# Router of two batches moved from TensorE to GpSimd and VectorE, and one bias row added by VectorE

**Profiler page.** How to read it: one execution, slowest core, us unless ns; L and a number is a source line. 1 busy time by engine, 2 the same in 40 slices (tenths; PEclk the granted TensorE clock), 3 DMA queues, 4 the chain that set the end, 5 groups by cost and what they waited for, 6 DMA issues and landing times.

```text
span 137.4 us, 2335 instructions
## 1 busy us (share of the span) xinstructions
PE 133.8 (97%) x749; PEld 113.7 (83%) x749; DVE 92.9 (68%) x224; ACT 82.8 (60%) x171; POOL 99.3 (72%) x102
## 2 busy tenths in 40 slices
PE   7999999999999999999999999999999999999992
PEld 7665898998999899978987888888878888889991
DVE  1678893949973959148857687996946657386552
ACT  3327886593869367994256849836556365654650
POOL 2609999999799969599964946688678566656560
PEclk9999999999999999999999999999999999999999
DMA  4999499069100400520000821000006102000002
GB/s 128 275 332 409 121 340 382 26 192 321 45 5 2 153 0 5 149 80 0 0 0 7 321 92 44 2 0 0 0 7 246 62 0 76 0 0 5 0 0 76
DMA packets 7811, 13.41 MB, mean 98 GB/s; under 512 B 724, under 2 KB 4344, under 8 KB 7544
## 3 DMA queue, kind: packets, MB, share of 16 engines
q1 hardware_dynamic: 7800, 13.27, 28.6%
HBM read 12.73 MB, written 0.54 MB: 97 GB/s over the span
## 4 chain that ended last, share of the span: by engine, by line
PE 94%; ACT 2%; DVE 1%; issue 1%
PE scores L1142 11%; PE scores L1144 11%; PE scores L1143 11%; PE side L1167 8%; PE side L1142 7%; PE side L1144 7%; PE side L1143 7%; PE side L1254 7%; PE scores L1223 3%; PE scores L1224 3%; PE scores L1228 3%; PE side L1318 2%; PE side L1179 2%; PE scores L1195 2%; PE side L1265 1%
## 5 line engine op out<-in xcount | busy, mean ns | idle before, releaser
L530 POOL TENSOR_TENSOR probsT_lo<-probs,probsT_hi 128x512 fp32r<-128x512 f32 x20 | 25.7, 1283 | 13.7 <-ACT probsT_hi L689 13.7
L1142 PE MATMUL scores<-xn2T_hi,w_hi 128*128 128x512 f32 (+1 forms) x64 | 25.4, 396 | 0.0
L1144 PE MATMUL scores<-xn2T_hi,w_lo 128*128 128x512 f32 (+1 forms) x64 | 24.4, 381 | 0.0
L1143 PE MATMUL scores<-xn2T_lo,w_hi 128*128 128x512 f32 (+1 forms) x64 | 24.4, 381 | 0.0
L1037 DVE TENSOR_TENSOR probs<-scores,probs 128x512 f32<-128x512 f32 x20 | 13.8, 691 | 12.2 <-ACT probs L683 7.2
L689 ACT ACTIVATE probsT_hi<-probs 128x512 fp32r<-128x512 f32 x20 | 12.7, 634 | 15.5 <-DVE probs L1037 15.5
L530 POOL TENSOR_TENSOR probsT_lo<-ctx_sb,probsT_hi 128x512 fp32r<-128x512 f32 x10 | 13.5, 1346 | 7.7 <-ACT probsT_hi L689 7.7
L683 ACT ACTIVATE probs<-scores 128x512 f32<-128x512 f32 x31 | 18.1, 587 | 0.8 <-PE scores L1144 0.8
L1167 PE MATMUL side<-ident,probs 128*128 128x128 f32 (+1 forms) x104 | 14.1, 273 | 0.3 <-DVE probsT_lo L843 0.3
L1144 PEld LDWEIGHTS scores<-xn2T_hi,w_lo 128*128 128x128 f32 x64 | 12.0, 188 | 2.5
L584 ACT ACTIVATE probs<-scores,neg_max 128x577 f32<-128x577 f32 (+1 forms) x13 | 11.8, 915 | 3.7 <-DVE neg_max L797 3.7
(11 more groups left out here) (198 smaller groups left out, 334.4 us busy)
## 6 DMA issues: line engine op xcount, KB each, us to landing
w_raw<-in_w_dram SPq DMA_DIRECT2D x12, 256.0 KB, 2.9
ctx_sb<-in_ctx_dram SPq DMA_DIRECT2D x4, 512.0 KB, 6.7
ctx_sb<-gates_scratch SPq DMA_DIRECT2D x2, 1024.0 KB, 4.6
ctxT_raw<-in_ctxT_dram SPq DMA_DIRECT2D x3, 512.0 KB, 3.8
ctx_sb<-in_ctx_dram SPq DMA_DIRECT2D x4, 256.0 KB
ctxT_raw<-in_ctxT_dram SPq DMA_DIRECT2D x3, 289.0 KB, 4.2
x<-in_ctxT_dram SPq DMA_DIRECT2D x2, 256.0 KB, 4.4
out_dram<-x_sb SPq DMA_DIRECT2D x4, 128.0 KB, 1.7
```

What stands on the lines that cost most here:

```text
L530: nc.gpsimd.tensor_tensor(h_lo[:, n % 3, :], h_f[n % 3], h_hi[:, n % 3, :].bitcast(F32), ALU.subtract).then_inc(hl_done, 1)
L1142: nc.tensor.matmul(dst, lhs_hi, rhs_hi, start=first, stop=False)
L1143: nc.tensor.matmul(dst, lhs_hi, rhs_lo, start=False, stop=False)
L1144: return nc.tensor.matmul(dst, lhs_lo, rhs_hi, start=False, stop=last)
```

**Starting point.**

| what | value |
|---|---|
| median of 3 runs | 139.28 us (139.09 to 139.38) |
| the profiled execution | 139.18 us, span 137.4 us |
| granted TensorE clock over the span | 1.00 |
| PE busy | 133.8 us (97%), 749 matmuls |
| DVE busy | 92.9 us (68%) |
| ACT busy | 82.8 us (60%) |
| POOL busy | 99.3 us (72%) |
| chain that ended last | PE 94%, ACT 2%, DVE 1%, issue 1% |

**Computes.**

```python
def _L0_xattn_ref(k, v, q, Wk, Wv, bv, Wq, bq, Wo, bo):
    ...
    vp = jnp.einsum('bsd,ed->bse', v, Wv) + bv
    ...
    ctx = jnp.einsum('bqk,bkd->bqd', probs, vp)
    return jnp.einsum('bqd,ed->bqe', ctx, Wo) + bo

def _L0_ffn_ref(x, router_w, router_b, w1, w3, w2):
    B, S, D, F, E, K = (4, 256, 128, 512, 4, 2)
    ...
    logits = xf @ router_w + router_b
    probs = jax.nn.softmax(logits, axis=-1)
    top_p, top_i = jax.lax.top_k(probs, K)
    top_p = top_p / jnp.sum(top_p, axis=-1, keepdims=True)
    gates = jnp.zeros((T, e), xf.dtype).at[jnp.arange(T)[:, None], top_i].add(top_p)
    h = jax.nn.silu(jnp.einsum('td,edf->etf', xf, w1)) * jnp.einsum('td,edf->etf', xf, w3)
    expert_out = jnp.einsum('etf,efd->etd', h, w2)
    out = jnp.einsum('te,etd->td', gates, expert_out)
    return out.reshape(b, s, d)

x = x + _L0_xattn_ref(ctx_1024, ctx_1024, _layernorm(x, axis=-1), ...)
x = x + _L0_ffn_ref(_layernorm(x, axis=-1), ...)
```

**Change tried.** The router's logits of batches 2 and 3 are no longer made by `fill_logits` on TensorE. The router's weights, transposed, are loaded on all 128 rows (into the storage of the raw context, 256 KB by DMA). GpSimd multiplies each of the batch's two token tiles by them (`router_product`, 128 x 4 x 128 elements, behind `low` of units 3 and 4, and of 8 and 9). VectorE sums 128 x 1024 products by row and adds the router's bias (`sum_products`, behind unit 7 and unit 12). Some small steps move by a unit. In the early part, bo is no longer multiplied by a row of ones on TensorE: it lies on all rows, and VectorE adds it while it takes the bv product out of PSUM, which ScalarE did before.

```diff
-        ones_row = sb("ones_row", [1, P])
...
-        wv_sb, woT, bo_sb = small_sb[:, 0:D], small_sb[:, D:2 * D], small_sb[0:1, 2 * D:3 * D]
+        wv_sb, woT, bo_sb = small_sb[:, 0:D], small_sb[:, D:2 * D], small_sb[:, 2 * D:3 * D]
...
+        router_rows = ctxT_raw[:, 0:E * D].rearrange("p (e d) -> p e d", d=D)
+        router_products = ctxT_raw[:, E * D:E * D + NJ * E * D].rearrange("p (j e d) -> p j e d", e=E, d=D)
...
-        late = {2: [("logits", 2), ("attn", 3)], 3: [("gates", 0)], 7: [("xn2T", 3)], 9: [("logits", 3)],
+        late = {2: [("attn", 3)], 3: [("gates", 0)], 8: [("xn2T", 3)],
                 16: [("gates", 1)], 20: [("x2T", 0), ("x2T", 1)], 26: [("x2T", 2), ("x2T", 3)]}
...
+            sp.wait_ge(ctxT_split, 2 * (B - 1))
+            sp.dma_start(router_rows, router.rearrange("(o e) d -> o e d", o=1).broadcast_to([P, E, D])).then_inc(router_loaded, 16)
             spread_gates(0)
...
+            def router_product(b, j):
+                pool.wait_ge(router_loaded, 16)
+                pool.wait_ge(xn2_ready, NJ * b + j + 1)
+                if b == B - 1:
+                    pool.wait_ge(products_summed, 1)
+                nc.gpsimd.tensor_tensor(router_products[:, j], router_rows,
+                                        xn2[:, j, :].rearrange("p (o d) -> p o d", o=1).broadcast_to([P, E, D]),
+                                        ALU.mult).then_inc(products_ready, 1)
...
             for n in range(2, UNITS):
                 if n == 5:
                     rstd_of(1, var2_ready, rstd2_ready, B)
-                if n == 12:
+                if n == 13:
                     gate_exp(1)
                 if n == 18:
                     whole_x()
                 if n not in LOW_ON_DVE:
                     low(n)
+                if n in (3, 4):
+                    router_product(B - 2, n - 3)
+                if n in (8, 9):
+                    router_product(B - 1, n - 8)
...
-                    take(("out_bias",))
-                    copy(out_bias[:, :], bank(("out_bias",))[:, 0:D], ("out_bias",))
...
+            def take_out_bias():
+                s = ("out_bias",)
+                dve.wait_ge(filled, place[s] + 1)
+                nc.vector.tensor_tensor(out_bias[:, :], bank(s)[:, 0:D], bo_sb, ALU.add).then_inc(dve_took, 1)
...
+            def sum_products(b):
+                dve.wait_ge(products_ready, NJ * (b - 1))
+                lg = logits[:, NJ * b:NJ * (b + 1), :]
+                nc.vector.tensor_reduce(lg, router_products, AXX, ALU.add).then_inc(products_summed, 1)
+                dve.wait_ge(products_summed, b - 1)
+                then(nc.vector.tensor_tensor(lg, lg, rb_sb.rearrange("p (o e) -> p o e", o=1).broadcast_to([P, NJ, E]), ALU.add))
...
                 if n == 2:
                     make_gates(0)
-                    take_logits(2)
...
-                if n == 5:
+                if n == 6:
+                    dve.wait_ge(products_ready, NJ)
                     ln2(3)
-                if n == 8:
+                if n == 7:
+                    sum_products(2)
+                if n == 9:
                     xn2T_low(3)
-                if n == 11:
-                    take_logits(3)
+                if n == 12:
+                    sum_products(3)
                     shift_logits(1)
-                if n == 12:
+                if n == 13:
                     compare_logits(1)
-                if n == 13:
+                if n == 14:
                     rank_experts(1)
...
-                    pe.wait_ge(consts_ready, CONSTS)
-                    fill_product(("out_bias",), (bv_sb.broadcast_to([P, P]), woT), (ones_row[:, :], bo_sb))
+                    fill_product(("out_bias",), (bv_sb.broadcast_to([P, P]), woT))
...
-    small[0, 2 * D:3 * D] = inputs["L0_xattn_bo"]
+    small[:, 2 * D:3 * D] = inputs["L0_xattn_bo"]
```

More of the change, by code:

```diff
@@ L19, with xattn_moe_program @@
 AXX = mybir.AxisListType.X
-def xattn_moe_program(nc, x, ctx, ctxT, front, small, w1, w3, w2, out):
+def xattn_moe_program(nc, x, ctx, ctxT, front, small, router, w1, w3, w2, out):
     B, S, D = x.shape
@@ L55, in xattn_moe_program @@
     WARM = 6
-    CONSTS = 2
     EPS = 1e-5
@@ L200, in xattn_moe_program @@
         q_made, xn1T_batch1, xn1T_batch1_ready = sem("q_made"), sem("xn1T_batch1"), sem("xn1T_batch1_ready")
-        router_ready = sem("router_ready")
+        router_ready, router_loaded = sem("router_ready"), sem("router_loaded")
+        products_ready, products_summed = sem("products_ready"), sem("products_summed")
         second_scored, second_exped, third_scored = sem("second_scored"), sem("second_exped"), sem("third_scored")
@@ L207, in xattn_moe_program @@
         stored = sem("stored")
-        consts_ready, ident_ready = sem("consts_ready"), sem("ident_ready")
+        ident_ready = sem("ident_ready")
         pool_step = sem("pool_step")
@@ L233, in xattn_moe_program @@
         dve_step = sem("dve_step")
-        READERS = {"out_bias": "A", "vo_w": "A", "xn1T": "A", "q": "Q", "probsT_both": "D", "probsT": "A", "probsT_split": "AD",
+        READERS = {"out_bias": "D", "vo_w": "A", "xn1T": "A", "q": "Q", "probsT_both": "D", "probsT": "A", "probsT_split": "AD",
                    "attn": "D", "xn2T": "AD", "logits": "D", "gates": "A", "x2T": "D", "last_y": "D"}
@@ L476, in bias_x @@
                 if b == 0:
-                    pool.wait_ge(act_took, takes(("out_bias",), "A"))
+                    pool.wait_ge(dve_took, takes(("out_bias",), "D"))
                     pool.wait_ge(x0_loaded, 16)
@@ L499, in _ @@
             rstd_of(0, var1_ready, rstd1_ready, 1)
-            nc.gpsimd.memset(ones_row[:, :], 1.0).then_inc(consts_ready, 1)
             nc.gpsimd.affine_select(out=below[:, :, :], in_=below[:, :, :], compare_op=ALU.is_ge, fill=1.0, base=0,
-                                    pattern=[[-1, E], [1, E]], channel_multiplier=0).then_inc(consts_ready, 1)
+                                    pattern=[[-1, E], [1, E]], channel_multiplier=0)
             nc.gpsimd.memset(euler[:, :], 2.718281828459045).then_inc(pool_step, 1)
@@ L958, in _ @@
                     ln1_stats(2)
+                    take_out_bias()
                 if b >= 2:
@@ L1567 @@
     arrays, args = {}, []
-    for name, a in (("x", x), ("ctx", ctx), ("ctxT", ctxT), ("front", front), ("small", small),
+    for name, a in (("x", x), ("ctx", ctx), ("ctxT", ctxT), ("front", front), ("small", small), ("router", inputs["L0_ffn_router_w"].T),
                     ("w1", inputs["L0_ffn_w1"]), ("w3", inputs["L0_ffn_w3"]), ("w2", inputs["L0_ffn_w2"])):
```

**Effect.** Slower: a run takes 2.6% more time than it did.

The change made the kernel slower. In the first measurement it took 145.06 us (142.24 to 145.53, 5 runs) against 139.09 us (138.84 to 139.38), ratio 1.0261 with the interval 1.0218 to 1.0305. Measured again unchanged, it took 142.44 us (141.82 to 142.63) against 139.26 us, ratio 1.0205 (1.0143 to 1.0267). The ratios leave out executions that lie more than 1.5% above the quickest of their kernel: three of the first five (145.06 to 145.53 us), and single ones of the kernel before (142.58, 142.69 and 142.92 us). The cost to explain is about 3.2 us (142.44 less 139.26), or 2.9 us by the second ratio.

What follows compares the result with a forecast made beforehand. The prediction took TensorE, busy 97% of the span, to bound the kernel. It summed 139.28 - 1.15 + 0.3 + 0.1 + 1.15 = 139.68 us, lowered to 139.5 us for small gaps, range 138.5 to 140.3 us.

Steps and rivals of the forecast that it cites:

- 1.55 us of waits: Experts' stage: TensorE loses 0.3 us at unit 5, 0.1 to the products of units 8 and 9, 1.15 at unit 13.
- 1.15 us of savings: TensorE's list: two router products removed give 0.45 and 0.36 us, the bo row an estimated 0.35 us.
- TensorE bounds the kernel, so what leaves its list shortens the time, provided the others keep up.: Whole kernel: TensorE is busy 97% of the span; removals from its list were to save 1.15 us.
- The saving of the router products: Experts' stage, TensorE: one removed router product gives 0.45 us, that of batch 2, ahead of another small one, 0.36 us.
- The bo row: TensorE's list: removing the bo row gives an estimated 0.35 us.
- Low part of unit 5: GpSimd, experts' stage: two products and the rstd stand ahead of it, so it comes 0.3 us too late for TensorE.
- The products of units 8 and 9 take up about the slack that is there, 0.1 us lost.: GpSimd, experts' stage: router products, 1.1 to 1.3 us each, about fill the slack; TensorE loses 0.1 us.
- Unit 13: GpSimd: the gates' power waits for VectorE's row sum and small steps, so the low part comes 1.15 us late for TensorE.
- Part of such waits is usually taken up by small gaps.: Whole kernel: small gaps absorb part of the waits, so the summed 139.68 us was lowered to 139.5 us.

**Why the prediction was right in direction and wrong in size.**

The forecast was 139.5 us, 0.2 us slower, within 138.5 to 140.3 us; the change costs 3.2 us (142.44 us measured again), and the first measurement lay higher still at 145.06 us. The direction came from setting 1.55 us of waits against 1.15 us of savings (0.45 + 0.36 + 0.35, which is 1.16). Slower was given a chance of 0.48, and the 0.2 us between 139.5 and 139.28 us are less than the 0.3 us by which three runs of the kernel before differed, so there is luck in it.

**The main cause.** GpSimd's four products and VectorE's two row sums stand ahead of work that TensorE waits for. With both taken out (four products left out, 4 of each 128 elements summed), and all else of the change kept, the kernel took 139.30 us; with both in, 142.44 us: 3.1 us. The table gives what TensorE lost at each place, in us, from the starts of its matmuls in the profiles; a unit stands for its output product.

| kernel | unit 5 | unit 8 | unit 10 | unit 13 | gates | unit 19 | sum | stage |
|---|---|---|---|---|---|---|---|---|
| the whole change | 0.64 | 0.96 | 0.78 | 1.57 | 0 | 0 | 3.95 | 83.1 |
| products, sums of 4 of each 128 | 0.64 | 0.07 | 0.81 | 0.66 | 0 | 0 | 2.18 | 81.4 |
| no products, whole sums | 0 | 0.79 | 0 | 1.36 | 0 | 0 | 2.15 | 81.4 |
| no products, sums of 4 of each 128 | 0 | 0 | 0 | 0.41 | 0.44 | 0.29 | 1.14 | 80.4 |

The products make the waits of units 5 and 10, the row sums that of unit 8 and most of that of unit 13, and at each unit the two parts add up. The stage grows by 1.0 us from either part alone and by 2.7 us from both. The missing 0.7 us is no interplay of the two: it is the 0.44 and 0.29 us at the gates and unit 19, which the other three kernels don't lose, as TensorE comes there later. (The sum of a row less the 0.9 us of the router products is what the stage exceeds the 80.1 us of the kernel before by.)

**"TensorE bounds the kernel, so what leaves its list shortens the time, provided the others keep up."** The saving of the router products was sized right, its worth was not. Each one gone gave 0.45 us (0.45 and 0.36 forecast). With the products and sums out of the way these 0.9 us were still lost by the end (last row of the table). The trace points to the moved small steps: maximum, shift and power of the second gates now come one unit later, and the power started at 92.38 us instead of 92.31 although TensorE was 0.89 us ahead, and took 3.36 instead of 2.90 us. TensorE's gain ran into a chain that had not become shorter. No run moved these steps back alone, so that they are the reason is argued and not shown.

**The bo row, 0.35 us forecast.** It left TensorE's list and gave 0.60 us there: with products and sums out, TensorE was 0.06 us ahead of the kernel before at 20.4 us and 0.66 us ahead at 22.3 us. In the end it was worth nothing: 139.16 against 139.19 us with this part alone. At 25.86 us TensorE had to wait 0.47 us for GpSimd's normalised tile of batch 2, and was then level with the kernel before. GpSimd had itself waited 3.87 us for the context's DMA, until 10.43 us, and worked almost without a pause from there to that tile; the change doesn't bring the context forward. With the router part alone TensorE reached the same place early too, by a start that happened to be 0.6 us quicker, and waited 0.48 us. Where TensorE was late anyway, by the slow start of the first profile after, the 0.60 us stayed: 1.87 us behind the kernel before at 20.4 us, 1.27 us at 22.3 us.

**Low part of unit 5, 0.3 us forecast.** 0.64 us measured. The order was read right; the second product took 1.76 us instead of 1.1 to 1.3, beside a subtraction of VectorE from SBUF operands, which took 0.95 instead of 0.69 us, and each wait costs TensorE 0.27 us more than the idle time recorded for it.

**"The products of units 8 and 9 take up about the slack that is there, 0.1 us lost."** This step failed most: 0.78 us at unit 10, and 0.96 us at unit 8, which was not forecast at all. In the kernel before, the low part of unit 10 was ready 0.78 us before TensorE took it, which is less than one product of 1.28 us, and two stand ahead of it. At unit 8 the forecast looked only at GpSimd. With the products left out, unit 10 waited no more but unit 8 still lost 0.79 us; with the sums cut to 4 of each 128 elements it lost 0.07 us. There VectorE is the one that is late: `combine`, which empties the accumulator of the first expert, was ready 0.55 us before it was needed, and the row sum ahead of product 8 takes 1.21 us (1.2 forecast). The normalisation ahead of it, 2.26 instead of 1.30 us, makes it later still.

**Unit 13, 1.15 us forecast.** The mechanism was right, and the size was 1.57 us: the steps between product and power took the 1.8 us forecast, but the power took 3.28 instead of 2.90 us. But it was not a removable cost by itself. With the power made a multiplication of 0.60 us, that wait fell to 0.13 us, and the kernel still took 142.09 us, as TensorE then lost 0.94 us to the gates behind unit 16 and 0.31 us at unit 19.

**"Part of such waits is usually taken up by small gaps."** There are no such gaps: TensorE starts a matmul every 0.23 us, and the four waits reach the end in full (3.95 - 0.90 = 3.05 us; the stage grew by 3.0 us). The forecast's own sum with the measured terms is 139.28 - 0.90 + 0.64 + 0.96 + 0.78 + 1.57 = 142.33 us, against 142.44 us measured.

**The rest of the 145.06 us.** The profiled execution of 143.65 us entered the stage 1.41 us later than the kernel before, since its matmuls between 5.5 and 9.8 us ran slower, down to half pace. The bo part alone showed the same start in its profile at an unchanged median, and the whole change measured again did not show it. So it isn't bound to the router part; what brings it about, whether the bo part makes it more frequent, and what brought the first measurement to 145 us beyond this, stays open.

**What to carry to other kernels.**

Where one engine starts work without a gap, look at when each of the others delivers, unit by unit, and not at their busy share: GpSimd was 72% busy and VectorE 68%, and at the units where the new work went they were ready 0.78 and 0.55 us ahead of TensorE, less than one product or one row sum. Follow both lists, since a wait that is cured on one may only uncover another behind it. Work taken off the busiest engine is worth something only if the chains that feed it get shorter too; ask first what it will wait for next.

**What the runs showed of the hardware.**

GpSimd and VectorE slow each other: where they overlap, one of the two operations is the longer. GpSimd's subtraction of 128x512 elements took 1.08 to 1.33 us by itself, and up to 1.76 us beside VectorE's operations on two SBUF inputs, in the kernel before too (1.73 us at 88.89 us). The router product took 1.76 us in one such overlap. In another it kept its 1.30 us, and VectorE's accumulation of 128x512 took 1.40 instead of 0.69 us (at 91.59 us after the change). The Trainium skill, "GPSIMD Engine Reference", section 8 (Key points), says that the engine shares its SBUF interfaces with VectorE and contends with VectorE's instructions of two SBUF inputs. These durations agree.

The same two matmul passes at the start of the very same kernel, the whole change, held TensorE for 1.71 us in one profile and for 0.96 us in the other, with no wait in the trace that explains it, and behind the same matmuls since 0.76 us. The granted clock reads 1.00 (the upper level, 2.4 GHz) over the passes in both profiles. The Trainium skill, "TensorE: Matmul & The Clock Gate", Part 1, section "What's actually happening", says that the point at which the clock rises depends on where the kernel's first matmul falls, and varies from run to run. Half the pace in one profile would fit it; as the granted clock shows no lower level there, no run here proves it.
